# Two-layer graph network: whole records in one array, gathers and scatters straight to and from it, factor gathers straight into place

**Profile.** How to read it: one execution, slowest core, us unless ns; L and a number is a source line. 1 busy time by engine, 2 the same in 40 slices (tenths; PEclk the granted TensorE clock), 3 DMA queues, 4 the chain that set the end, 5 groups by cost and what they waited for, 6 DMA issues and landing times. The chain is left out here.

```text
span 3423.8 us, 69227 instructions
## 1 busy us (share of the span) xinstructions
PE 1943.0 (57%) x9465; PEld 1136.4 (33%) x9465; DVE 2587.5 (76%) x12088; ACT 2064.9 (60%) x5029; POOL 2194.8 (64%) x2359
## 2 busy tenths in 40 slices
PE   6998555387778875988988988333432333000000
PEld 4776444244444543444444444111111111000000
DVE  7998999998988985777878787645656666555554
ACT  6998888367666763777777777425554600344443
POOL 5665666266666665666667666466765666677776
PEclk9999999799999996677677676555555555555555
DMA  3301444266666664677777777566766733222221
GB/s 118 116 22 37 112 105 108 53 171 188 186 183 183 187 180 117 160 183 177 179 179 186 183 181 169 153 149 167 204 177 164 198 97 77 70 72 69 72 74 53
DMA packets 736768, 467.17 MB, mean 136 GB/s; under 512 B 411287, under 2 KB 622546, under 8 KB 736728
## 3 DMA queue, kind: packets, MB, share of 16 engines
q1 hardware_dynamic: 636084, 321.23, 34.4%
q0 software_dynamic: 75296, 92.22, 12.7%
q10 hardware_dynamic: 25348, 53.33, 4.9%
HBM read 271.38 MB, written 197.86 MB: 137 GB/s over the span
## 5 line engine op out<-in xcount | busy, mean ns | idle before, releaser
L976 POOL DMA_INDIRECT rec<-rec_sb,pos x392 | 395.6, 1009 | 236.8 <-issue 228.0
L1686 POOL DMA_INDIRECT rows_H<-tab,at_H x424 | 408.2, 963 | 211.7 <-DVE at_H L1750 110.7
L1177 POOL DMA_INDIRECT rows_M<-x_ext,at_M x400 | 380.2, 951 | 194.3 <-issue 188.8
L1966 POOL DMA_INDIRECT out_x<-res_L,to_L x384 | 373.8, 973 | 139.8 <-issue 100.8
L1718 ACT ACTIVATE node_H<-node_H,mean,M2n 125x64 f32<-125x64 f32 x800 | 273.6, 426 | 256.8 <-issue 150.4
L1858 PE MATMUL zT_H<-ident,z_H 128*64 128x128 f32 x496 | 150.5, 408 | 443.2 <-issue 347.9
L876 PE MATMUL gps<-table,hiT 125*128 125x400 bf16 x1568 | 311.2, 343 | 85.0 <-DVE picked L810 83.9
L394 POOL DMA_INDIRECT rows_x<-in_x,at_x x196 | 190.6, 973 | 118.3 <-issue 68.8
L553 POOL DMA_INDIRECT rows_y<-in_x,at_y x196 | 188.2, 960 | 118.0 <-ACT edge_x L580 64.3
L787 DVE SCALAR_TENSOR_TENSOR eq<-srcbc,recs,mask 128x128 bf16<-128x128 f32 (+3 forms) x392 | 194.6, 551 | 65.8 <-DMA srcbc<-src_rows 65.5
L1983 ACT ACTIVATE std_L<-M_L,coef 128x2 f32<-128x2 f32 x192 | 56.7, 296 | 284.4 <-DVE M_L L2045 284.2
(11 more groups left out here) (327 smaller groups left out, 6280.2 us busy)
## 6 DMA issues: line engine op xcount, KB each, us to landing
tab<-given_M SPq DMA_DIRECT2D x98, 384.0 KB
hibc_f<-dst_hi_rows SPq DMA_DIRECT2D x98, 256.0 KB
hibc<-hi_rows SPq DMA_DIRECT2D x98, 256.0 KB
srcbc<-src_rows SPq DMA_DIRECT2D x98, 256.0 KB
tab<-given_M SPq DMA_DIRECT2D x98, 256.0 KB
own<-given_M SPq DMA_DIRECT2D x98, 256.0 KB
own_L<-own SPq DMA_DIRECT2D x192, 128.0 KB
x_ext<-wide SPq DMA_DIRECT2D x100, 241.5 KB
```

The lines of the kernel that those rows point to most:

```text
L976: pool.indirect_dma_start(out=d.rec, out_offset=bass.IndirectOffsetOnAxis(ap=pos[:, s, j:j + 1], axis=0), in_=rec[:, s, j, :], in_offset=N ...
L1177: pool.indirect_dma_start(out=rows[:, s, j, :], out_offset=None, in_=d.x_ext, in_offset=bass.IndirectOffsetOnAxis(ap=at[:, s, j:j + 1], ax ...
L1686: pool.indirect_dma_start(out=rows[:, s, j, :], out_offset=None, in_=gather, in_offset=bass.IndirectOffsetOnAxis(ap=at[:, s, j:j + 1], axi ...
L1966: pool.indirect_dma_start(out=d.out, out_offset=bass.IndirectOffsetOnAxis(ap=to[:, s, j:j + 1], axis=0), in_=res[:, s, j, :], in_offset=No ...
```

**Old kernel.**

| what | value |
|---|---|
| time, median of 3 | 3424.88 us (3422.96 to 3433.43) |
| profiled execution: its own time, its span | 3425.53 us, 3423.8 us |
| busy share of the span | PE 57%, DVE 76%, ACT 60%, POOL 64% |
| mean granted clock of TensorE | 0.725 |
| gathers and scatters on POOL (mean of one) | about 0.95 to 1.01 us |

**Reference program.**

```python
def _L0_gnn_ref(x, W, b, edge_index):
    tgt, src = edge_index                      # tgt = src array, src = dst array of the call
    edge_feat = concatenate([x[tgt], x[src] - x[tgt]], axis=1)
    h = relu(edge_feat @ W + b)
    return maximum(segment_max(h, tgt, num_segments=x.shape[0]), 0.0)

def _L1_gnn_ref(x, edge_index, W1, b1, W2, b2):
    row, col = edge_index
    deg = segment_sum(ones, col)
    deg_inv_sqrt = ...                         # deg ** -0.5, clamped, 0 where deg is 0
    norm = deg_inv_sqrt[row] * deg_inv_sqrt[col]
    coeffs = softmax(W2 @ relu(W1 @ [x.mean(0), stats] + b1) + b2)
    result = coeffs[0] * x
    tx = x
    for k in range(1, 6):
        tx = segment_sum(norm[:, None] * tx[col], row)
        result = result + coeffs[k] * tx
    return result

edge_index = stack([src, dst])
x = _layernorm(x + _L0_gnn_ref(x, W0, b0, edge_index))
x = _layernorm(x + _L1_gnn_ref(x, edge_index, W1, b1, W2, b2))
```

**Modification.** Records stand whole in `edge_x` (64 values and two ids); gathers write into it by indices of `x_at` and scatters read from it, with no copies by ScalarE. GpSimd's loops in these stages are unrolled; four gathers are in flight, each behind the fourth before it; 220 of the 392 lie in the counting stage, the others in the lookup stage. In the edge pass the factors go straight into `k.Ds`, spread between the row gathers, and the `target` step stands one period earlier. The late round's scatters stand at the head of the stage of results.

```diff
-        edge_x = sb("edge_x", [P, EB, 4, C])
+        edge_x = sb("edge_x", [P, EB, 4, EXT])
+                dve.tensor_copy(edge_x[:, :, :, C:EXT].rearrange("p b j w -> p (b j) w"), recs[:, 0:ET, :])
...
 # counting stage, gpsimd (the lookup stage has the same with range(GATHERS, ET); GATHERS = 220)
-                with pool.Fori(0, EB // 2) as i:
-                    for s in range(2):
-                        again, before = settle(pool, k, i + 1, i)
-                        pool.wait_ge(at_ready[s], again)
-                        pool.wait_ge(kept[s], before)
-                        for j in range(2):
-                            pool.indirect_dma_start(
-                                out=rows_x[:, s, j, :], out_offset=None, in_=d.x,
-                                in_offset=bass.IndirectOffsetOnAxis(ap=at[:, s, j:j + 1], axis=0),
-                            ).then_inc(gathered[s], 16)
+                for t in range(GATHERS):
+                    if t >= 4:
+                        pool.wait_ge(x_gathered[t % 4], t // 4 * 16)
+                    pool.indirect_dma_start(
+                        out=edge_x[:, t // 4, t % 4, 0:C], out_offset=None, in_=d.x,
+                        in_offset=bass.IndirectOffsetOnAxis(ap=x_at[:, t:t + 1], axis=0),
+                    ).then_inc(x_gathered[t % 4], 16)
+                for s in range(4):
+                    pool.wait_ge(x_gathered[s], GATHERS // 4 * 16)
 # counting stage, scalar (the lookup stage likewise)
-                        fetch(i + 1, s)
-                        act.activation(edge_x[:, ds(i * 2 + s, 1), 0:2].rearrange("p a j c -> p (a j) c"), rows_x[:, s],
-                                       ACT.Copy).then_inc(kept[s], 1)
...
 # placement stage, scalar
-                def records(i, s):
-                    act.wait_ge(scattered[s], i * 64)
-                    act.activation(rec[:, s, :, 0:C], edge_x[:, ds(i + s * (EB // 2), 1)]
-                                   .rearrange("p a j c -> p (a j) c"), ACT.Copy)
-                    factor(i, s)
-                    act.activation(rec[:, s, :, C:EXT], recs[:, ds(i * 4 + s * (ET // 2), 4), :], ACT.Copy
-                                   ).then_inc(rec_ready[s], 1)
-                        records(i, s)
+                        factor(i, s)
 # placement stage, gpsimd
-                with pool.Fori(0, EB // 2) as i:
+                for i in range(EB // 2):
                     for s in range(2):
-                        again, = settle(pool, k, i + 1)
-                        pool.wait_ge(pos_ready[s], again)
-                        pool.wait_ge(rec_ready[s], again)
+                        pool.wait_ge(pos_ready[s], i + 1)
                         for j in range(4):
                             pool.indirect_dma_start(
                                 out=d.rec, out_offset=bass.IndirectOffsetOnAxis(ap=pos[:, s, j:j + 1], axis=0),
-                                in_=rec[:, s, j, :], in_offset=None, bounds_check=REC - 1, oob_is_err=False,
+                                in_=edge_x[:, i + s * (EB // 2), j, :], in_offset=None, bounds_check=REC - 1, oob_is_err=False,
                             ).then_inc(scattered[s], 16)
...
 # edge pass, gpsimd
-            def factors(q, b, known):
-                ...
-                pool.tensor_copy(d_at[:, b], k.to[:, ds(at_tile, D_GT)]).then_inc(d_ready[b], 1)
-                pool.wait_ge(d_ready[b], issued)
-                for j in range(D_GT):
-                    pool.indirect_dma_start(
-                        out=d_got[:, b, j:j + 1], out_offset=None, in_=d.factor, ...
-                    ).then_inc(d_in[b], 16)
-            def factors_kept(q, b):
-                pool.wait_ge(d_in[b], landed)
-                pool.tensor_copy(k.Ds[:, ds(at_tile, D_GT)], d_got[:, b]).then_inc(d_kept[b], 1)
+            def factor(t):
+                pool.wait_ge(told, t // GT + 1)
+                pool.indirect_dma_start(
+                    out=k.Ds[:, t:t + 1], out_offset=None, in_=d.factor,
+                    in_offset=bass.IndirectOffsetOnAxis(ap=k.to[:, t:t + 1], axis=0),
+                    bounds_check=N - 1, oob_is_err=False,
+                ).then_inc(d_all, 16)
+            asked = 0
+            for g in range(NG):
+                gather(g)
+                upto = max(0, (g - 8) * D_GT * 4 // 9)
+                for t in range(asked, upto):
+                    factor(t)
+                asked = max(asked, upto)
+            for t in range(asked, EARLY_D):
+                factor(t)
+            pool.wait_ge(d_all, EARLY_D * 16)
 # edge pass, vector
-            pipeline(dve, NG, NS, (2, NG - 1, target), (3, NG - 1, mark), ...
+            pipeline(dve, NG, NS, (1, NG - 1, target), (3, NG - 1, mark), ...
...
 # last sum pass, gpsimd: the wait for l_res_ready and node_away, the 8 scatters and the wait for them go
 # results, gpsimd
             end = rounds_end(pool)
+            for j in range(NS * HT):
+                pool.indirect_dma_start(
+                    out=d.out, out_offset=bass.IndirectOffsetOnAxis(ap=k.late_to[:, j:j + 1], axis=0),
+                    in_=k.late_row[:, j, :], in_offset=None, bounds_check=N - 1, oob_is_err=False,
+                ).then_inc(k.late_away, 16)
             with pool.Fori(0, end) as i:
+                pool.wait_ge(k.late_away, NS * HT * LATE * 16)
```

More of the change, by code:

```diff
@@ L76 @@
 D_GT = 3
+GATHERS = 220
 LATE = 1
@@ L185, in build @@
             sum_pass(nc, d, k, "H2", 2, gather=d.tab[0], store=d.tab[1][:, 0:C], chunks=(40, 56))
-            with nc.sbuf_tensor("ahead", [P, ROUNDS * 4 * HT * C], FP32) as k.ahead:
+            with (nc.sbuf_tensor("ahead", [P, ROUNDS * 4 * HT * C], FP32) as k.ahead,
+                  nc.sbuf_tensor("late_to", [P, 4 * HT], U32) as k.late_to):
                 sum_pass(nc, d, k, "H1", 1, gather=d.tab[1], chunks=(56, NCH), late=ROUNDS - LATE)
@@ L218, in count_and_place @@
         cnt = sb("cnt", [NP, 3, NC])
-        x_at = sb("x_at", [P, ET + 8], U32)
+        x_at = sb("x_at", [P, ET], U32)
         lo8, power = sb("lo8", [P, BLK * P]), sb("power", [P, BLK * P])
@@ L288, in _ @@
                 dve.memset(rec0[:, :, C:EXT], float(N)).then_inc(init, 1)
-                dve.memset(x_at[:, ET:], 0)
                 dve.wait_ge(ids_ready, 16 * 10)
@@ L355, in count_and_place @@
         pairs = lambda *names: [[sem(f"{nm}{s}") for s in range(2)] for nm in names]
-        at_ready, gathered, kept = pairs("at_ready_x", "gathered_x", "kept_x")
+        x_gathered = [sem(f"x_gathered{s}") for s in range(4)]
         with ExitStack() as inner:
@@ L363, in count_and_place @@
             zero = isb("zero", [P, BANK], BF16)
-            at = isb("at_x", [P, 2, 2], U32)
-            rows_x = isb("rows_x", [P, 2, 2, C])
             cps = [inner.enter_context(nc.psum_tensor(f"cps{w}", [NP, 2, BANK], FP32)) for w in range(3)]
@@ L387, in _ @@
             def _(pool):
-                with pool.Fori(0, EB // 2) as i:
-                    for s in range(2):
-                        again, before = settle(pool, k, i + 1, i)
-                        pool.wait_ge(at_ready[s], again)
-                        pool.wait_ge(kept[s], before)
-                        for j in range(2):
-                            pool.indirect_dma_start(
-                                out=rows_x[:, s, j, :], out_offset=None, in_=d.x,
-                                in_offset=bass.IndirectOffsetOnAxis(ap=at[:, s, j:j + 1], axis=0),
-                            ).then_inc(gathered[s], 16)
+                for t in range(GATHERS):
[7 more added lines that the diff above has]
+                    pool.wait_ge(x_gathered[s], GATHERS // 4 * 16)
             @block.scalar
             def _(act):
-                def fetch(i, s):
-                    act.wait_ge(gathered[s], i * 32)
-                    act.activation(at[:, s], x_at[:, ds(i * 8 + s * 4, 2)], ACT.Copy).then_inc(at_ready[s], 1)
                 def dst_rows(i, u):
@@ L414, in dst_rows @@
                     act.activation(ohd[:, u], far[:, u], ACT.Relu, bias=1.0, scale=-1.0).then_inc(dst_ready[u], 1)
-                for s in range(2):
-                    fetch(0, s)
                 act.wait_ge(init, 3)
@@ L436, in _ @@
                     done, = settle(sp, k, c)
-                    sp.wait_ge(kept[0], done)
+                    sp.wait_ge(dst_ready[0], done)
                     sp.dma_start(parts[:, ds(c, 1), :], rec0[:].rearrange("p r f -> p (r f)").unsqueeze(1)
@@ L462, in count_and_place @@
         byte_done, shifted, near_ready, flagged, hotq = pairs("byte_done", "shifted", "near_ready", "flagged", "hotq")
-        weighted, added_f, at_ready, gathered, kept = pairs("weighted", "added_f", "at_ready_y", "gathered_y", "kept_y")
+        weighted, added_f = pairs("weighted", "added_f")
         flags_ready, zero_ready, acted = sem("flags_ready"), sem("zero_ready_f"), sem("acted")
@@ L477, in count_and_place @@
```

(101 more changed lines are left out.)

**After the run.** The edit saved 3.9% of the run time.

The change takes the median from 3424.55 us (3422.96 to 3433.43) to 3297.61 us (3279.11 to 3304.87). The ratio is 0.9608, 95% interval 0.9587 to 0.9628.

What follows compares the result with a forecast made beforehand. It took VectorE to bound placement and lookup, PE's clock to limit the edge pass, and ScalarE, PE and VectorE to be close in counting. 3424.9 - 58 - 40 - 16 - 1 = 3310 us, range 3262 to 3362.

Steps and rivals of the forecast that it cites:

- Placement: Record placement, 700 to 1340 us: without ScalarE's copies and scatter wait, 58 us off, most of VectorE's 65.5 us wait.
- the limit that the forecast named: Placement stage: VectorE, busy 553.1 of 640 us before, becomes the limit once ScalarE's wait and copies go.
- The hold that it feared here: Placement, in the 3480 us slow case: the stage stays held by scatter landings on the positions.
- Counting: Counting stage, 24 to 343 us: ScalarE loses its fetch and keep copies, 16 us off.
- ScalarE loses its copies, so the stage falls: Counting: without ScalarE's fetch and keep copies the stage falls towards PE (294.6 us) and VectorE (291.1); 16 us off.
- The forecast's other limit: Counting stage: its fall is held by 220 gathers in a row on GpSimd; 16 us off remains.
- Edge pass: Edge pass, 1340 to 2150 us: gathers start sooner, cutting VectorE's 61.0 us wait for gathered rows; 40 us off.
- the one on the clock: Edge pass: PE, busy 703.7 of 810 us at granted clock 0.69, keeps part of the 61.0 us from coming back.
- The forecast's slow case: Factor gathers between row gathers double VectorE's 61.0 us edge-pass wait, placement stays held: 3480 us; slower given 0.04.
- Lookup: Lookup stage, 343 to 660 us: VectorE is busy 313.9 of 317 us, so dropping ScalarE's copies gives nothing.
- End of the last sum pass: The late round's eight scatters move from there to the wait for the first results: 1 us off.

**Why the prediction was right in its total and wrong in two stages.**

The time forecast was 3310 us (3262 to 3362), and 3297.6 us was measured. The total is near by luck: two misses of opposite sign cancel.

**Placement: forecast -58 us, measured -57.1 us. Right, with its reason.** ScalarE's copy of a record waited for the scatter of two turns before (120.0 us in the trace before); as ScalarE is in order, the row loads were released late, and VectorE waited 65.5 us for them. With that wait alone put back into the changed kernel, and none of the copies, the stage took 632.7 us instead of 570.7, VectorE waited 58.4 us for row loads again, and the kernel took 3365.4 us. After the change VectorE is busy 562.7 of 580 us: the limit that the forecast named. The hold that it feared here, VectorE waiting for scatters to land, is 1.3 us.

**Counting: forecast -16 us, measured +35.3 us. Wrong; the step that failed is "ScalarE loses its copies, so the stage falls".** The copies did go, but the one ahead of the loop was the first activation of the stage and had carried the load of the function table. Without it the automatic load sits at the first activation of the loop body: 49 loads of 1283 ns, 62.9 us of ScalarE, which was the nearest limit. A turn of the loop, two half turns, took 5.88 us before (half turns began at 101.95 and 104.89 us, 2.94 us apart) and 6.71 us after (loads at 33.22 and 39.93 us). With one small activation put ahead of the loop, the lookup stage began 30.2 us sooner and the kernel took 3259.73 us. The forecast's other limit was also mis-sized: even then the stage ended 5.1 us later than before, not 16 us sooner, since the 220 gathers that GpSimd now does in this stage ran to 320.8 us and 11.2 us more passed behind them, 9.03 us of it in GpSimd's drain instruction. Whether fewer gathers in this stage would end it sooner was not tried.

The Trainium skill, "ScalarE: Activation LUTs", section "What ACT_TABLE_LOAD costs", gives about 1283 ns for the load and about 1380 ns for a drain with it, 2.66 us in all, for each switch to another table set. The trace agrees with the load to the nanosecond; of the drain it shows nothing (the activation before ends at 33.20 us, the load starts at 33.22 us and the next activation at 34.51 us). As 49 switches by the page they would be 130 us, as an estimate; the trace shows 62.9 us.

**Edge pass: forecast -40 us, measured -102.6 us from first to last row gather, and +8.4 us behind it. The direction and the cause were right; the step that failed is the one on the clock, that PE at a clock of 0.69 eats part of the gain.** The waits for gathered rows fell from 82.7 to 12.9 us, as foreseen. PE's granted clock did not stay at 0.69: it rose to 0.82, PE's busy time fell from about 700 to 595 us for the same matmuls, and the periods over 8.2 us went from 65 to 11 of 96. A period at the lower clock (1.2 GHz) is bound by PE and takes about 8.9 us where it is unbroken; one at the upper clock (2.4 GHz) takes about 6.4 us. So the clock was a part of what late gathers cost, not a limit behind them. Both parts of the change count: with the stretch behind the pass included, the earlier target step alone took 55.4 us off, GpSimd's direct factor gathers in an unrolled loop alone 52.7 us, both 94.3 us (105.3 and 109.9 us in two other traces of the same pass). The forecast's slow case, factor gathers that double VectorE's wait and bring 3480 us, did not come, as that wait fell; nor does its time follow from its terms, as 61.0 us on top of 3424.9 would be 3486.

That PE's pauses bear on the clock was tried by itself: with the pause of 1.3 us in each period partly filled by repeated matmuls, the clock of the pass was 0.90, where three traces of the unfilled pass have 0.82, 0.84 and 0.86, and it fell 4 times in the pass, where it fell 14, 11 and 12 times in those. In the changed kernel each of the 14 falls came behind a pause of PE of 1.2 to 1.6 us and each rise behind work with hardly a gap; but most pauses of that size brought no fall. The pass did not get shorter by the filling (690.4 us): one stretch at the lower clock lasted eight periods, each made longer by the added work. How much of the 102.6 us is the clock's and how much the waits' own was not separated, and why the clock comes back sooner in some stretches of unbroken work than in others is open.

The Trainium skill, "TensorE: Matmul & The Clock Gate", section "What's actually happening", says that the lower clock is the default and that activity releases it. The higher clock and fewer falls with the filled pause agree, and so do the rises behind unbroken work; that PE stood at 0.50 for 9.00 us of unbroken work before the change, and at 0.56 over 100 us in which it was busy for 97.5 us (with the filled pause), does not by itself, and there the measurement stands.

Of the 8.4 us behind the pass, 5.1 come from the spread of the factors: 18 of them were left behind the last row gather (2012.3 to 2035.5 us), GpSimd's last instructions and its drain (4.9 us) ended late, and the next stage's first VectorE instruction came 6.9 us after VectorE was done, where it had been 1.8 us. From the start of the pass's closing work to the sum passes it was 35.1 us, against 29.9 before and 29.9 with the target step alone moved, whose factors are as before. The other 3.2 us lie ahead of the closing work, where VectorE waited 4.2 us for the last gathered rows; why these came late was not tried.

**Lookup: forecast 0, measured +3.0 us (with the prefix sums).** VectorE is busy 312.0 of 317 us as before.

**End of the last sum pass: forecast -1 us, measured -7.0 us; the term was mis-sized.** Before, 8 scatters ended at 2902.5 us and the stage of results began on VectorE at 2915.8 us; between them GpSimd's drain took 8.9 us. After, no scatter stands there, and that stage begins 3.1 us behind the last VectorE instruction.

The main causes of the 127 us are therefore: -57 us from the removed wait of ScalarE for scatters, and -94 us net from gathers that are no longer late in the edge pass, with PE's clock rising as it waits less; +35 us from a table load that the removal of a copy moved into a loop are set against them (30.2 us came back when the load was put ahead of the loop).

**What to carry to other kernels.**

When an activation is removed, look at which activation is now the first one: if it stands in a loop, the table load stands there too, and one tiny activation ahead of the loop buys it back. When PE waits for late data and its granted clock is below 1, price the waits with the clock: what the pass loses is counted in periods at the lower clock, not in microseconds of waiting. Of a wait that one engine makes in order, ask what stands behind it: here a wait for a scatter cost another engine's row loads. A stage that ends on GpSimd's indirect DMAs pays GpSimd's drain too (4.6 to 9.0 us here), unless another engine still works beside it.

**What the runs showed of the hardware that was not expected.**

- A stage whose last work is an indirect DMA of GpSimd ends late: from the end of the last one to the first instruction of the next stage it was 11.2 us (320.8 to 332.0, the run with the table loaded ahead), 13.3 us (2902.5 to 2915.8, before) and 8.2 us (1325.5 to 1333.7, before). Where VectorE ended last it was 0.6 us (326.3 to 326.9, before) and 3.1 us (2789.1 to 2792.2, after). Most of the first three is one instruction, GpSimd's drain at the end of the stage, behind which the engines are released together: 9.03, 8.89 and 4.64 us. What sets its length is open.
- PE can stay at the lower clock while it has no pause at all: one stretch of 88.8 us, eight periods of 9.9 to 10.6 us, in the run with the filled pause.
- The four timed executions of after spread over 25.8 us, and the fastest (3279.11 us) has the highest granted clock of the span (0.770, against 0.756 in the two slowest, 3303.43 and 3304.87 us).
